# First weights on ScalarE's DMA queue, a shorter filler, and another order of work in head 0 of a decoder layer

## The diff under test

Three things. ScalarE's own DMA queue now issues the first head's weights and the four pieces of value weights at the start of its program; SyncE issues the four token tiles and then goes straight on to the rotary tables. The filler ahead of the first query is 9 matmuls long instead of 18, and the first of the four chunks of the product for value tile 1 moves ahead of the transposes of tiles 2 and 3. In head 0 the last chunk of the next group's values moves behind the contexts, VectorE computes masks and maxima before `separate(0)`, and the low part of value tile 0 is computed after the low parts of the first query and keys.

```diff
-FIRST_WAIT = 18
+FIRST_WAIT = 9
@@ SyncE
-            tokens(0)
-            tokens(1)
-            head_weights(0)
-            for c in range(KC):
-                value_weights(0, c)
-            tokens(2)
-            tokens(3)
+            for t in range(TT):
+                tokens(t)
             sp.dma_start(rope_t[:, :, :], rope_in).then_inc(s_rope, 16)
@@ TensorE
-            def values(g, t):
+            def values(g, t, chunks=range(KC)):
...
-                for c in range(KC):
+                for c in chunks:
...
-                last.then_inc(s_v, 1)
+                if KC - 1 in chunks:
+                    last.then_inc(s_v, 1)
...
             values(0, 0)
+            values(0, 1, range(1))
             transpose_x(2)
             transpose_x(3)
-            values(0, 1)
+            values(0, 1, range(1, KC))
             rows_of_roots()
             first_keys(True)
...
                 transpose_probs(s)
-                if s in VALUES:
+                if s == 0:
+                    values(*VALUES[s], range(KC - 1))
+                    contexts(s)
+                    values(*VALUES[s], range(KC - 1, KC))
+                elif s in VALUES:
                     values(*VALUES[s])
                     contexts(s)
-                    for t in range(QT if s > 0 else 0):
+                    for t in range(QT):
                         output_tile(s - 1, t, s)
@@ ScalarE
+            act.dma_start(wqk_raw[:, 0, :, :], wqk_in[0]).then_inc(s_wqk[0], 16)
+            for c in range(KC):
+                act.dma_start(wv_raw[:, c, :], wv_in[0, :, c, :]).then_inc(s_wv[c], 16)
+
             hi_of_x(0)
@@ VectorE
             lo_of_x(2)
             lo_of_x(3)
-            lo_of_values(0, 0)
...
             lo_of_qk(0, 0)
             lo_of_qk(0, 1)
+            lo_of_values(0, 0)
...
-                if s < DECODED_IN_HEADS:
+                if 0 < s < DECODED_IN_HEADS:
                     separate(s)
                 mask_and_maxima(s)
+                if s == 0:
+                    separate(s)
                 if s < DECODED_IN_HEADS:
                     combine(s)
```

## The program it belongs to

```python
def reference(x, ctx, ...):                       # x (4, 512, 512), ctx (4, 512, 256), float32
    x = x + attn(layernorm(x), Wq, Wk, Wv, Wo)    # 16 heads of 128, rotary embedding, causal softmax
    x = x + xattn(layernorm(x), ctx, Wq, bq, Wk, bk)
    x = x + ffn(layernorm(x), gate, up, down)     # weights 512 x 4096 as packed 4-bit codes with scales

def attn(x, Wq, Wk, Wv, Wo):
    q, k, v = heads(x @ Wq), heads(x @ Wk), heads(x @ Wv)
    q, k = rope(q), rope(k)
    scores = where(causal, -1e30, q @ k.T / sqrt(128))
    return merge(softmax(scores) @ v) @ Wo
```

## The kernel as it stood

| what | value |
|---|---|
| median of 3 runs | 367.23 us (366.58 to 382.18) |
| profiled execution: its own time | 366.53 us |
| its span, slowest of 8 cores | 363.3 us (cores 363.3 to 364.0) |
| TensorE matmuls busy | 351.2 us, 97% |
| VectorE busy | 314.2 us, 86% |
| ScalarE busy | 197.2 us, 54% |
| GpSimd busy | 79.2 us, 22% |
| chain that ended last | TensorE 86%, VectorE 9%, issue 2%, ScalarE 2% |
| own token tiles (256 KB each), issue to landing | 3.2 us median |
| other token tiles (256 KB each), issue to landing | 8.4 us median |
| value weights in the first 70 us (256 KB each), issue to landing | 6.6 us median |

### One profiled run, no edit

One profiled execution on the slowest core, in us unless ns is written; L12 is line 12 of the kernel. 1 busy time (PEld: TensorE's weight loads), 2 busy tenths in 40 slices (PEclk: granted clock), 3 DMA queues, 4 the chain that ended last, 5 costly groups with the idle time before them and its releaser, 6 DMA issues.

```text
span 363.3 us, 6054 instructions; the slowest of 8 cores (363.3 to 364.0 us)
## 1 busy us (share of the span) xinstructions
PE 351.2 (97%) x2178; PEld 310.6 (86%) x2178; DVE 314.2 (86%) x640; ACT 197.2 (54%) x346; POOL 79.2 (22%) x53
## 2 busy tenths in 40 slices
PE   8999899999999999999999798899999999999996
PEld 8988788888888888887776578899999999999995
DVE  5989889788797877878678898999999999999953
ACT  3448655766557665566676623565444444555520
POOL 0055345533355412442554000000000000000000
PEclk9999999999999999999999999999999999999999
DMA  7995554437642264321110000001011100000001
GB/s 195 296 272 115 152 135 97 103 81 137 172 131 71 53 185 110 108 81 31 51 60 0 1 2 26 33 29 31 30 44 41 35 29 31 29 31 0 2 0 58
DMA packets 13852, 28.03 MB, mean 77 GB/s; under 512 B 1664, under 2 KB 4480, under 8 KB 13824
## 3 DMA queue, kind: packets, MB, share of 16 engines
q1 hardware_dynamic: 13824, 27.66, 28.1%
HBM read 27.13 MB, written 0.52 MB: 76 GB/s over the span
## 4 chain that ended last, share of the span: by engine, by line
PE 86%; DVE 9%; issue 2%; ACT 2%; POOL 0%; DVEq 0%; POOLq 0%; ACTq 0%
PE bank L408 24%; PE bank L410 23%; PE bank L409 23%; PE bank L570 2%; PE bank L488 2%; PE bank L531 2%; PE bank L512 2%; PE bank L515 2%; PE bank L513 2%; DVE w_f L1058 1%; DVE w_lo L1064 1%; PE bank L546 1%; DVE ln_stats L898 1%; PE bank L526 1%; PE bank L536 1%
## 5 line engine op out<-in xcount | busy, mean ns | idle before, releaser
L408 PE MATMUL bank<-xT,w_hi 128*128 128x256 f32 x252 | 70.9, 281 | 0.0
L410 PE MATMUL bank<-xT,w_lo 128*128 128x256 f32 x252 | 70.9, 281 | 0.0
L409 PE MATMUL bank<-xT,w_hi 128*128 128x256 f32 x252 | 70.8, 281 | 0.0
L710 ACT ACTIVATE w_hi<-w_f 128x1024 fp32r<-128x1024 f32 x48 | 50.5, 1056 | 28.6 <-DVE w_f L1058 27.7
L374 POOL TENSOR_TENSOR wh_lo<-wqk_raw,wh_hi 128x1024 fp32r<-128x1024 f32 x15 | 36.0, 2399 | 106.8 <-ACT wh_hi L710 106.8
L1064 DVE TENSOR_TENSOR w_lo<-w_f,w_hi 128x1024 fp32r<-128x1024 f32 x45 | 53.7, 1220 | 0.3 <-ACT w_hi L710 0.3
L409 PEld LDWEIGHTS bank<-xT,w_hi 128*128 128x128 f32 x252 | 47.6, 189 | 0.5
L408 PEld LDWEIGHTS bank<-xT,w_hi 128*128 128x128 f32 x252 | 47.5, 189 | 0.5
L410 PEld LDWEIGHTS bank<-xT,w_lo 128*128 128x128 f32 x252 | 47.5, 189 | 0.0
L408 PE MATMUL bank<-xT,wh_hi 128*128 128x256 f32 (+1 forms) x132 | 44.5, 337 | 0.0
L410 PE MATMUL bank<-xT,wh_lo 128*128 128x256 f32 (+1 forms) x132 | 44.0, 333 | 0.0
(11 more groups left out here) (129 smaller groups left out, 813.2 us busy)
## 6 DMA issues: line engine op xcount, KB each, us to landing
wqk_raw<-wqk_in SPq DMA_DIRECT2D x16, 512.0 KB, 3.7
wv_raw<-wv_in SPq DMA_DIRECT2D x16, 256.0 KB, 6.9
wo_raw<-wo_in SPq DMA_DIRECT2D x16, 256.0 KB, 4.4
scales_gu<-scales_gu_in SPq DMA_DIRECT2D x16, 256.0 KB, 3.2
packed<-codes_in SPq DMA_DIRECT2D x16, 192.0 KB, 5.4
x<-x_in SPq DMA_DIRECT2D x2, 256.0 KB, 3.2
x_others<-x_in SPq DMA_DIRECT2D x2, 256.0 KB, 8.4
rope_t<-rope_in SPq DMA_DIRECT2D x1, 512.0 KB, 9.0
```

Source lines behind the costliest of these rows:

```text
L408: pe.matmul(dst, hi, rhi, start=first, stop=False)
L409: pe.matmul(dst, hi, rlo, start=False, stop=False)
L410: return pe.matmul(dst, lo, rhi, start=False, stop=last)
L710: act.activation(dst, src, ACT.Copy).then_inc(done, 1)
```

## Timing with the edit

Run time went up by 2.0%.

The changed kernel takes 374.20 us (four runs, 373.86 to 374.61) against 367.37 us before: ratio 1.0199, 95% interval 1.0183 to 1.0215, so 6.8 us slower. Some executions of a program on 8 cores run with a lower clock on some of the cores whatever the kernel; they are left out as disturbed, and where few whole executions were undisturbed the spans of the undisturbed cores stand beside.

What follows compares the result with a forecast made beforehand. The prediction took TensorE, busy for 97% of the span, as the bound. It summed -1.2 (start) + 1.1 (wait) + 0.5 (VectorE) to about +0.4 us, added 0.4 us for the tokens, and forecast 368.0 us, range 366.0 to 370.2.

Steps and rivals of the forecast that it cites:

- the delay of the tokens: At the start: own tokens share the 16 DMA engines with 512 KB of weights on another queue; +0.4 us on average.
- the extreme case: Strongest way to a clearly slower time: own tokens and last value weights both land a microsecond or more late; 370.5 us.
- the gain of the start: Ahead of the first query: nine fewer filler matmuls start it 1.5 us sooner; 1.1 to 1.2 us kept to head 0's scores.
- head 0 gives it back: In head 0: longer wait behind the contexts costs 1.1 us, VectorE's new order 0.3 to 0.8 us more.
- the wait for the context's low part: End of head 0: values' copy and low part now follow TensorE's last work; about 2.2 us for 1.02, costing 1.1 us.
- VectorE's later probabilities: In head 0: VectorE idles for the scores, then makes TensorE wait for probabilities or their low part; 0.3 to 0.8 us.
- The net of start and head 0: Start's gain and head 0's two costs together: -1.2 + 1.1 + 0.5, about +0.4 us.

## Review

### Why the prediction was wrong

**Main cause.** ScalarE's queue and SyncE's draw on the same 16 DMA engines. With the first weights on ScalarE's queue, the weights had 72% of them from 3 to 5 us and the tokens' queue 30%, where before the tokens' queue had them all; the second own token tile came to VectorE at 9.49 us instead of 4.58 on core 0, the slowest (3 to 5 us late over the eight cores), and everything that leads to the first query hangs on it. With the loads changed and nothing else the kernel took 373.2 and 373.5 us against 367.4 before; with only the loads put back in the changed kernel it took 368.15. That is about 6 of the 6.8 us. Keeping one queue and only moving the other tiles ahead of the weights left the own tiles on time and cost 1 us on the median core, so it is the second queue and not the order. The Trainium skill's page "DMA: Bandwidth & Descriptors" (section "Queues, rings and completion order") says that each DMA engine goes round robin between the queue rows that have work, one packet at a time; the trace agrees for these two microseconds: 89 packets of weights moved and 84 on the tokens' queue, nearly as many (on the eight cores 0.8 to 1.1 for one). The bytes were far from even, 0.36 MB against 0.16, because the weights' packets were about 4 KB and the others about 2 KB. That the size of the packets made the shares is a reading of these rows; no run changed it.

**The step that failed: the delay of the tokens was mis-sized.** The prediction named this risk, priced it at 0.4 us on average, and put "a microsecond or more" into the extreme case at 370.5 us. Measured, it was 4.9 us on core 0 and 3 to 5 us over the eight cores. It could have been bounded from the trace of the kernel before: the tokens stood at the head of the one queue, that queue had all the engines from 3 to 5 us (101%), and the second own tile came to VectorE at 4.58 us, 2.9 us after the first bytes moved at about 1.7 us. A second stream that takes half of the engines makes these 2.9 us twice as long, an estimate of +2.9 us, where the sum had 0.4. With the 30% that the tokens' queue kept, which only the trace of the changed kernel shows, the same working gives +6.7 us.

**A step that was missing: the clock.** The prediction had no clock in it. Twice the change makes TensorE wait longer: on core 0 4.74 us for the tokens (before, none), and 1.99 us behind the contexts of head 0 (before, 1.02). In the first, the granted clock fell to 0.50 and stayed there from 9 to 15 us on core 0. With the clock at the start held up by 32 warm-up matmuls instead of 12 the kernel took 372.68 us, 1.5 less; the start accounts for 0.5 to 1 us of this, and the rest came from a fall of the clock behind head 0 on two cores of eight instead of six. After the second wait, the clock fell to its 1.2 GHz level on some cores: with the last value chunk behind the contexts as the only edit, four cores of eight showed it and ended at 366.4 to 367.0 us, the four that did not at 364.3 to 364.7. Of these 2.3 us about 1.5 are the clock's; 0.9 was there before it fell. The slowest core sets the time, 370.0 us for that kernel. The page "TensorE: Matmul & The Clock Gate" of the Trainium skill (section "Part 1: The HAM clock gate") says that the level follows how busy the array has been; this trace agrees, with the lower level behind the waits of 4.74 us and, on some cores, 1.99 us, and none behind the single wait of 1.02 us in the kernel before.

**Right on core 0, too high on the mean: the gain of the start.** Said: nine filler matmuls fewer let the first query start near 9.9 us, and VectorE's low parts of the other tiles cut the gain to 1.1 to 1.2 us up to the scores of head 0. With the loads put back the query started at 9.90 on core 0, the keys of the other tiles 1.0 us and the scores of head 0 1.4 us sooner; on the mean of the eight cores these scores started 0.7 us sooner. In the changed kernel itself this gain exists only under the 5 us that the tokens cost.

**Right: head 0 gives it back.** Said: the signal that the values are complete moves behind the contexts, ScalarE still copies the values before it splits the context, and the wait for the context's low part goes from 1.02 to about 2.2 us. Measured 1.99 on every core. For VectorE's later probabilities another 0.3 to 0.8 us was set aside. With the loads put back head 0 takes 12.6 us from its scores to those of head 1, before 11.06: 1.6 us more on every core, of which 0.97 is the wait and 0.6 the rest. The net of start and head 0 was put at +0.4 us; it is +0.2 on core 0 (39.95 for 39.78) and +0.9 on the mean of the cores. The fall of the clock behind that wait comes on top.

**Right on direction, wrong on range.** The forecast was 368.0 us, slightly slower, with 370.2 as the upper end. Of its 0.8 us above the kernel before, half was start and head 0, and half was the tokens, the right cause at about a tenth of its size. So the right direction owes little to the working. Without the 0.4 us for the tokens it gives 367.6 us; the kernel without the change of loads took 368.15 us, and the falls of the clock on four of its cores, about 1.5 us each, are larger than the difference.

A weight load that waits for the tokens does not rescue the change: with ScalarE's loads held until both own tiles had landed the tiles were on time (3.20 and 5.06 us), but the first weights took 8.9 us to land, TensorE waited 3.48 us for their low part, and the kernel took 371.4 and 373.0 us. Their first packet moved 4.0 us behind the request; until then SyncE's queue, with the other tiles, the tables and the second head's weights, had 92% of the engines. On one queue, as before, the order tokens, first weights, value weights was also the order in which TensorE needs the data; neither kernel with two queues kept it.

### What to carry to other kernels

When the DMA engines are already full in the first microseconds, a second issuing queue adds little: here two queues moved 0.52 MB from 3 to 5 us, one had moved 0.50 MB. It takes engines from whatever is at the head of the first. Before moving a load, read the queue shares of the stretch in which the earliest consumer waits, and price the first tile's delay as its transfer time divided by the share that it will keep. Half is a first guess; look also at the size of the packets on both queues, as here the queue with packets twice as large had 72%. When an edit lengthens a TensorE wait from one to two microseconds, count the clock too: here some cores paid about 1.5 us for it, and the slowest core is the time. Compare such cores from the same place in the program on, and all eight of them: cores of one execution differed by up to 2 us in when their tokens came.

### What was not expected of the hardware

Two queues with loads outstanding did not share the engines evenly in time: weights to tokens' queue 72% to 30% from 3 to 5 us, then 42% to 53% from 5 to 7 us. By packets the first stretch was nearly even, 89 to 84. And with the weights held back until the own tokens had landed, they were asked at 5.12 us, behind what SyncE had asked before, and moved nothing until 9.15 us. A single wait of 1.99 us in an otherwise busy stretch dropped the clock on four of eight cores of one execution and left it on the other four, with the same program and the same wait, and a core that had it needed about 1.5 us more from there to the end. With all loads on one queue and the other tiles ahead of the weights, one core of eight fell too (granted clock 0.50 from 19.2 us), behind two waits of 0.75 and 1.04 us that ended 2 us apart.
